# Four routed parts instead of three, all shared batches last, with re-spaced steps and fetches

## What was changed

The tiles are cut into four parts of 8, 12, 8 and 4 tiles (two, three, two batches and one) in place of three of 16, 8 and 8. The order becomes part 0, 1, 2, 3, then all eight shared batches, the last batch's shared work first among them. Units of the feed-forward: the pairs of a part are its tiles plus 7, so 23 + 15 + 15 = 53 routed units become 15 + 19 + 15 + 11 = 60, with 16 shared ones as before. Steps behind the attention are closer, the sort takes two of its steps in one slot for every part, fetches go at three in two slots and never in a slot that sends, and the combines follow the plan of the fetches. The last batch's second normalization moves from GpSimd to VectorE, and two steps of SyncE's queue (`gather_products`, `spread_inverses` of the last batch) come behind one more and two more loads.

```diff
-SPLITS = ((0, 16), (16, 24), (24, 32))
+SPLITS = ((0, 8), (8, 20), (20, 28), (28, 32))
...
-STEPS = {"rinv": 1, "mult": 3, "proj": 6, "stats": 7, "aggr": 8, "newton0": 9, "newton1": 10, "newton2": 11, "norm": 12, "split": 14, "logits": 18}
-LAST_STEPS = {"rinv": 2, "mult": 5, "proj": 6, "stats": 7, "aggr": 7, "newton0": 8, "newton1": 8, "newton2": 9, "norm": 9, "split": 12, "logits": 16}
-PART_STEPS = {"sort": 19, "count": 26, "weigh": 27, "rank": 28, "place": 29, "expert": 30, "send": 30}
-LAST_PART_STEPS = {"sort": 17, "count": 21, "weigh": 22, "rank": 23, "place": 24, "expert": 25, "send": 25}
+STEPS = {"rinv": 1, "mult": 3, "proj": 6, "stats": 6, "aggr": 7, "newton0": 8, "newton1": 9, "newton2": 9, "norm": 10, "split": 12, "logits": 16}
+LAST_STEPS = {"rinv": 2, "mult": 5, "proj": 6, "stats": 7, "aggr": 8, "newton0": 9, "newton1": 9, "newton2": 10, "norm": 10, "split": 11, "logits": 15}
+PART_STEPS = {"sort": 17, "count": 23, "weigh": 24, "rank": 24, "place": 25, "expert": 26, "send": 26}
+LAST_PART_STEPS = {"sort": 16, "count": 20, "weigh": 21, "rank": 22, "place": 23, "expert": 24, "send": 24}
...
-    return part_step_at("sort", g) + (k if SPLITS[g][1] < TILES else k // 2)
+    return part_step_at("sort", g) + k // 2
...
-ORDER = ("shared", 1), ("part", 0), ("part", 1), ("shared", 2), ("part", 2), ("shared", 5)
-SHARED_ORDER = (0, 6, 7, 1, 2, 3, 4, 5)
-SENDS, FETCHES = 2, 2
+ORDER = ("part", 0), ("part", 1), ("part", 2), ("part", 3), ("shared", 8)
+SHARED_ORDER = (7, 0, 1, 2, 3, 4, 5, 6)
+SENDS = 2
...
-COMBINE_LATE = 6
+COMBINE_LATE = 5
...
+def send_slot(g, i):
+    t = part_step_at("send", g)
+    return t + (i // SENDS if SPLITS[g][1] < TILES else i * 2 // 3)
...
+def plan_fetches():
+    slots, x = {}, 0
+    for g, (t0, t1) in enumerate(SPLITS):
+        for i in range(2 * t0, 2 * t1):
+            x = max(x, -(-FETCH_AT[g] * 3 // 2))
+            while sends_at(x * 2 // 3):
+                x += 1
+            slots[i] = x * 2 // 3
+            x += 1
+    return slots
...
+def rows_at(i):
+    b, r = divmod(i, TB)
+    return FETCH_SLOT[2 * ((b + 1) * TB - 1) + 1] + COMBINE_LATE + r
...
                 if q == X_RING:
                     turn_rows(B - 2)
+                if q == X_RING + 1:
                     gather_products(B - 1)
+                if q == X_RING + 2:
                     spread_inverses(B - 1)
...
-                if (b := batch_at("norm", t)) is not None:
+                if (b := batch_at("norm", t)) is not None and b < B - 1:     # GpSimd
...
+                if (b := batch_at("norm", t)) == B - 1:                       # VectorE
+                    dve.wait_ge(rstd_ready, b + 1)
+                    dve.wait_ge(xl_ready, b)
+                    for i in range(TB):
+                        k = b * TB + i
+                        last = nc.vector.tensor_scalar(hn[:, i, :], m.x_sb[:, k, :], m.stats[:, k, 0:1], m.rstd[:, k:k + 1], ALU.subtract, ALU.mult)
+                    last.then_inc(hn_ready, 1)
```

More of the change, by code:

```diff
@@ L610, in stores_before @@
     return sum(1 for quad in quads if quad.part <= part and quad.q % X_RING == k)
+def send_slot(g, i):
+    t = part_step_at("send", g)
+    return t + (i // SENDS if SPLITS[g][1] < TILES else i * 2 // 3)
 def sends_at(t):
[L615 to L619, removed]
-def fetches_at(t):
[L624 to L629, removed]
+    return [(g, t0 + i // 2, i % 2) for g, (t0, t1) in enumerate(SPLITS) for i in range(2 * (t1 - t0)) if send_slot(g, i) == t]
+def plan_fetches():
[8 more added lines that the diff above has]
+    return slots
+FETCH_SLOT = plan_fetches()
+LAST_FETCH = max(FETCH_SLOT.values())
+def fetches_at(t):
+    return [(next(g for g, (t0, t1) in enumerate(SPLITS) if t0 <= i // 2 < t1), i // 2, i % 2) for i in range(2 * TILES) if FETCH_SLOT[i] == t]
 def taken_after(b):
@@ L639, in added_at, with combined_first @@
     return FFN_AT + LATE + 1 + next(u for u, unit in enumerate(units) if unit.shared and unit.batch == b and unit.finishes)
+def rows_at(i):
+    b, r = divmod(i, TB)
+    return FETCH_SLOT[2 * ((b + 1) * TB - 1) + 1] + COMBINE_LATE + r
+def combined_first(b):
+    i = (b + 1) * TB - 1
+    return i < SPLITS[-1][0] and rows_at(i) < added_at(b) - 1
 def combined_at(i):
@@ L646, in combined_at @@
     b, r = divmod(i, TB)
[L647 to L654, removed]
+    return rows_at(i) if combined_first(b) else max(rows_at(i), added_at(b) + 1 + r)
+COMBINED = [combined_at(i) for i in range(SPLITS[-1][0])]
+assert COMBINED == sorted(COMBINED) and COMBINED[-1] < SLOTS
 def body(nc, m, ctx):
@@ L897, in _ @@
                                                  in_offset=bass.IndirectOffsetOnAxis(ap=place[:, k, i:i + 1], axis=0)).then_inc(fetched[i // TB], 16)
-            for t in range(SLOTS, SLOTS + TILES):
+            for t in range(SLOTS, LAST_FETCH + 1):
                 for g, i, k in fetches_at(t):
@@ L1434, in _ @@
                 for i in range(SPLITS[-1][0]):
-                    if combined_at(i) == t:
+                    if COMBINED[i] == t:
                         combine(i)
```

## The program it belongs to

```python
x = x + attention(layernorm(x), Wkqv, bkqv, Wp, bp)          # 16 heads, causal softmax
h = layernorm(x)
shared = (silu(h @ shared_gate.T) * (h @ shared_up.T)) @ shared_down.T
scores, indices = top_k(sigmoid(h @ router_w.T + routing_bias), 2)
w = scatter(indices, scores / scores.sum())                   # (token, expert), 2 of 8 nonzero
g = silu(einsum('th,ehi->tei', h, gate_w))                    # inner width I = 256
u = einsum('th,ehi->tei', h, up_w)
x = x + shared + einsum('tei,eih,te->th', g * u, down_w, w)
```

## The kernel as it stood

| what | value |
|---|---|
| time, median of 3 runs | 761.05 us (760.62 to 761.23) |
| the profiled execution's own time | 759.75 us |
| its span | 758.0 us |
| TensorE (PE) busy | 659.7 us, 87% |
| VectorE (DVE) busy | 558.4 us, 74% |
| ScalarE (ACT) busy | 456.4 us, 60% |
| GpSimd (POOL) busy | 285.4 us, 38% |
| mean granted TensorE clock, of full speed | 0.942 |

### Profiler output for the unedited kernel

How to read it: one execution, slowest core, us unless ns; L and a number is a source line. 1 busy time by engine, 2 the same in 40 slices (tenths; PEclk the granted TensorE clock), 3 DMA queues, 4 the chain that set the end, 5 groups by cost and what they waited for, 6 DMA issues and landing times.

```text
span 758.0 us, 16363 instructions
## 1 busy us (share of the span) xinstructions
PE 659.7 (87%) x5426; PEld 402.0 (53%) x5426; DVE 558.4 (74%) x1951; ACT 456.4 (60%) x796; POOL 285.4 (38%) x477
## 2 busy tenths in 40 slices
PE   5476699999999999999999978999998989949970
PEld 5462255545445545555545544455545878839740
DVE  3895677777888777777777878787746868638783
ACT  2251167766676677677667656667776676736650
POOL 3004022222233142232232215777337311777773
PEclk8686599999999999999999999999999999979996
DMA  8001034442321021121103012211233746556443
GB/s 231 28 0 44 0 87 141 126 113 79 106 59 52 16 77 48 37 64 60 37 27 89 25 36 52 81 50 63 75 85 98 157 121 132 134 125 143 114 111 102
DMA packets 106897, 61.14 MB, mean 81 GB/s; under 512 B 48008, under 2 KB 98592, under 8 KB 106816
## 3 DMA queue, kind: packets, MB, share of 16 engines
q1 hardware_dynamic: 70368, 29.40, 15.7%
q10 hardware_dynamic: 32352, 22.29, 9.8%
q0 software_dynamic: 4096, 8.40, 4.1%
HBM read 19.95 MB, written 31.06 MB: 67 GB/s over the span
## 4 chain that ended last, share of the span: by engine, by line
PE 51%; DVE 22%; POOL 6%; issue 6%; ACT 3%; DMA 2%; ACTq 0%; POOLq 0%; SPq 0%; DVEq 0%
DVE junk L1248 10%; PE bank L957 10%; PE bank L925 7%; PE bank L941 6%; PE bank L943 6%; PE bank L942 6%; POOL p_sb L896 4%; DVE ql L1227 3%; PE bank L912 3%; PE bank L914 3%; PE bank L913 3%; PE bank L1022 2%; PE bank L1023 2%; PE bank L1024 2%; ACT qh L1136 2%
## 5 line engine op out<-in xcount | busy, mean ns | idle before, releaser
L1248 DVE CUSTOM_DVE_ANT_0 junk<-bank,causal 128x512 bf16<-128x512 f32 (+3 forms) x512 | 222.0, 483 | 60.0 <-PE bank L925 60.0
L1152 ACT ACTIVATE p_sb<-bank,inv_scale 128x512 f32<-128x512 f32 (+1 forms) x384 | 222.4, 614 | 38.9 <-PE bank L943 32.3
L862 POOL TENSOR_SCALAR_AFFINE_SELECT p_sb<-p_sb 128x384 f32<-128x384 f32 x128 | 67.5, 527 | 333.0 <-ACT p_sb L1152 332.8
L925 PE MATMUL bank<-ah,qh 128*128 128x512 f16 (+3 forms) x512 | 137.2, 313 | 28.0 <-DVE low L1248 25.9
L942 PE MATMUL bank<-ql,ah 128*128 128x512 f16 (+3 forms) x512 | 154.0, 301 | 0.0
L943 PE MATMUL bank<-qh,al 128*128 128x512 f16 (+3 forms) x512 | 153.6, 301 | 0.0
L941 PE MATMUL bank<-qh,ah 128*128 128x512 f16 (+3 forms) x512 | 147.9, 302 | 0.0
L1136 ACT ACTIVATE qh<-bank 128x512 f16<-128x512 f32 x128 | 76.4, 597 | 83.4 <-PE bank L914 82.5
L1227 DVE TENSOR_TENSOR ql<-bank,qh 128x512 f16<-128x512 f32 x128 | 88.1, 688 | 47.1 <-ACT qh L1136 45.4
L925 PEld LDWEIGHTS bank<-ah,qh 128*128 128x128 f16 x512 | 51.4, 100 | 92.3 <-DVE low L1248 55.2
L887 POOL DMA_INDIRECT xs_dram<-rows,place x64 | 64.3, 1005 | 49.3 <-DVE place L1381 32.6
(11 more groups left out here) (219 smaller groups left out, 1135.6 us busy)
## 6 DMA issues: line engine op xcount, KB each, us to landing
o_dram<-oT ACTq DMA_DIRECT2D x32, 256.0 KB, 2.0
ys_dram<-ql ACTq DMA_DIRECT2D x25, 256.0 KB, 2.8
xs_dram<-causal ACTq DMA_DIRECT2D x7, 832.0 KB, 4.7
wst<-in_Wkqv SPq DMA_DIRECT2D x8, 264.0 KB, 4.4
x_sb<-in_x SPq DMA_DIRECT2D x8, 256.0 KB, 5.9
o_all<-o_dram SPq DMA_DIRECT2D x8, 256.0 KB
r_all<-r_dram SPq DMA_DIRECT2D x8, 256.0 KB
x_dram<-rows SPq DMA_DIRECT2D x8, 256.0 KB, 2.2
```

Source lines behind the costliest of these rows:

```text
L925: last = nc.tensor.matmul(m.psum[M_BANK[n % 2]][:, at:at + w], qh[:, u % RING, i * P:(i + 1) * P], m.ah[:, seg(b, N, w)], start=True, stop ...
L1152: nc.scalar.activation(p_sb[v % P_RING][:, S_AT[k]:S_AT[k] + S_WIDTH[k]], m.psum[S_BANK[k]][:, 0:S_WIDTH[k]], ACT.Exp, scale=m.inv_scale[: ...
L1248: last = nc.vector.tensor_tensor_reduce(out=junk[:, (3 * u + k) % 2, at:at + w], in0=m.psum[M_BANK[(3 * u + k) % 2]][:, at:at + w], in1=m. ...
```

## On the chip

New time over old: 1.0065, so slower.

The changed kernel takes 765.39 us (median of 11 runs, 762.87 to 766.65) against 760.63 us of the kernel before, timed beside it (11 runs, 757.01 to 762.7): a ratio of 1.0065, 95% interval 1.0045 to 1.0085. It is slower by 0.65%, where 753 us was forecast. Its profiled execution took 765.17 us with a span of 763.2 us.

The account below looks back on a forecast made before the run. The prediction took TensorE, full in the feed-forward except for a gap and the tail, as the bound. From 761 us, +13.5 - 11 - 11 + 1 = -7.5 us gave 753 us, range 744 to 762 us.

Parts of the forecast that it names:

- the opening claim: The change acts on the feed-forward, the last 190 us, where TensorE is full if nothing is missing.
- the closer steps and the moved normalization: Steps behind the attention and the last batch's second normalization: said to lie beside the path, with no term of their own.
- the sum: Feed-forward terms: +13.5 us for units, -11 for the gap, -11 for the tail, +1 for VectorE's pacing: -7.5 us.
- The 7 more units: Added routed units on TensorE's path in the feed-forward: 7 at 1.94 us each, +13.5 us.
- The gap of 9.7 us ahead of the last part: TensorE idle between 660 and 680 us, plus about 2 us from the lower clock: removed, -11 us in the sum.
- The end: Tail after the last matmul: fetches run under shared units, about 9 us in place of 20, -11 us.
- The rival named in the prediction: TensorE waits for the last batch's chain and new parts' rows; gap returns elsewhere, about 766 us; slower had chance 0.17.

## Looking back

### Why the prediction was wrong

**The main cause of the outcome.** The change made the kernel slower by 0.65% (765.39 against 760.63 us) because the attention, ahead of the feed-forward, became 9.2 us longer. With four parts of the tokens in place of three, two are now routed (sorted, ranked, placed) while the attention runs, where one was. A part routed there stretched its sixteen slots from about 60 us to 69.2 in the kernel before, to 69.2 in the changed one, and to 68.3 when the old steps were put back into it: the second part is the loss, in either spacing. In the changed kernel over half of a part's cost stands in one slot. The closer steps put the ranks of a part into one slot with the weighing and with a Newton step of the next batch, fourteen short operations one behind the other on VectorE, 3.3 us. TensorE, in program order, stands one slot behind with a transpose that needs the bank from which the ranks are read; it waited 3.4 and 3.5 us, and behind the first wait its clock was granted at 0.62. Nor is the price fixed: with the ranks, and the placing and sends that follow them, two slots later, the time was 759.24 us (ratio to the kernel before 0.9995, 0.9973 to 1.0017), and the attention took 478.8 us in place of 489.3.

**The step that failed** was the opening claim that the change acts on the feed-forward, the last 190 us, and with it that the closer steps and the moved normalization lie beside the path. The attention stood in the sum at nothing; measured, it is 9.2 us, since the routing of a part runs in it. And the closer steps are on the path: put alone into the kernel before, they made it 768.33 us (1.0105, 1.0067 to 1.0143), 8.5 us slower, more of it behind the attention than in it. The last batch's normalization on VectorE was not run alone.

**The 7 more units were sized rightly.** Forecast was 1.94 us each, 13.5 us. TensorE still does 124 matmuls in 10 us where it is full, the same 1.94 us a unit. From the first unit to the last it took 3.9 us longer: 13.5 us for the units, less 9.6 us that came back.

**The gap of 9.7 us ahead of the last part is gone, as forecast**, and 11 us was the forecast for it with the clock behind it. But the 9.6 us are a net number. Up to the 21st unit the changed kernel takes 59.2 us, TensorE idle for 12.3 of them, where it was 53.4 and 6.4. The two stretches don't hold quite the same units, since a shared batch stood first before; but TensorE was busy in them for 46.98 and 46.86 us. So the agreement with 11 us is partly luck: 5.9 us of new idle time stand against a larger gain in the later units.

**The end was forecast rightly in its difference.** The tail was to shrink by 11 us, from 20 to 9 us behind the last matmul. From TensorE's last matmul to the end of the span it went from 16.6 to 5.6 us; from the last unit's activation, from 24.5 to 12.2 us.

**What was missing is 9.2 + 4.5 us.** The feed-forward by itself came out near the sum, between +3.9 and -12.3 us: 8.4 us to the good, where the sum had -7.5. Against it stand the attention's 9.2 us and 4.5 us between the last head and the first unit. There GpSimd now sends rows and normalizes batch 6 between the masks of the last heads, with waits of TensorE of 2.0 and 3.1 us for a mask. With batch 6's normalization moved to VectorE that way took 31.1 us in place of 33.6, and with the sends moved away as well 28.6 us, where it was 29.1 before the change.

**The rival named in the prediction** gave nearly the right time, 766 us: without shared units at the start TensorE would wait for the last batch and for the rows of new parts, and the gap would come back elsewhere. Part of that is seen: 5.9 us more of idle time up to the 21st unit, with a wait of 1.7 us for rows of a part and one of 1.5 us for the last batch. From 640 to 750 us, though, TensorE was practically never idle, and the larger loss lies in the attention, of which the rival said nothing. That its sum came so near was in part luck.

**A rival that looked strong after the result fell:** that the closeness of the steps was all of it. Alone, with three parts, the closer steps do cost 8.5 us; but with all the old steps put back and four parts kept, the kernel took 770.02 us, more than the changed one. In the old spacing the count stands one slot behind the sort and the ranks one slot ahead of the transpose (waits of 1.8 us each in a part), a part costs the attention 9 us there too, and 18 sends fall between the last heads and the first unit.

**What stays open.** With the ranks later, a part's eight slots still cost 34 us against about 30 undisturbed; what that rest is made of was not isolated, nor whether the emptier slot or the greater distance to the transpose did it. The kernels with a shorter way from the last head to the first unit kept ratios of 1.0062 and 1.0064. The time came back in the first units and, in the second of them, also at the end. What paces the first twenty units then, the last batch's chain or something else, was not isolated. Nor was it tried to move the ranks later and the sends away in one kernel.

### What to carry to other kernels

When steps of a side chain are moved closer, check for each the distance in slots to the next instruction of the in-order main engine that needs its result or its buffer: here one slot ahead of such an instruction made it wait 3.4 us for a crowded slot, and three slots ahead left no such wait. When work is cut into more parts, count where each part's own fixed work falls: here a second part's routing came into the attention, for about 9 us. A change to a schedule that is shared by two phases must be costed in both, also in the one that the change doesn't mean to touch. And a gain at one place has to be followed to the next wait: a passage that got 2.5 us shorter here moved the time by nothing that could be told from the noise.

### What the runs showed of the hardware that was not expected

A wait of 3.4 us of TensorE made its slot about 5 us longer: the matmuls behind it ran at a mean granted clock of 0.62 over 4 us. With the ranks two slots later and the wait gone the clock stayed at 1.00 through the same stretch:

```profile
310.00:330.00 20.00, 17.69 (x133) 9.28 (x132) 18.04 (x85) 12.82 (x24) 6.39 (x14) 1.00 0.06 20
```

And an indirect DMA, though it only starts a transfer, holds GpSimd for about 1.26 us of its order (0.96 us busy and 0.30 us of issue). Two of them in a slot, behind the 1.27 us of a multiplication for the projection, put a mask late enough to stop TensorE for 2.0 us; with the sends moved elsewhere, and batch 6's normalization on VectorE, one wait of 0.7 us for a mask was left.
